# The masks of one row group in four go from VectorE to ScalarE and GpSimd, with a new order of loads and some moved steps

## The diff under test

- Of each tile's four banks of scores VectorE masks three. For the fourth ScalarE copies the scores from PSUM into `probs`, and GpSimd multiplies them there by the mask, in place. The heads wait for both; the next scores of this bank wait for the copy.
- Loads: `w_q`, `w_k` and `w_vb` have a semaphore each; the sync engine waits for the first sequence's rows before it issues the rest. The index tile is doubled, and GpSimd gathers the second sequence right behind the first.
- The first sequence's bias and statistics go row by row as the rows land, with the splits of `w_q` and `w_k` between them. The second sequence's statistics come first in its step on VectorE, and its normalisation on ScalarE comes ahead of the values.
- In every step VectorE does the last `attn_out` ahead of `gate_rank`, and ScalarE does `take_aw` ahead of the copy of the second half of q.

```diff
+GM = GROUPS - 1
...
-        idx = sb("idx", [P, T], U32)
+        idx = [sb(f"idx{i}", [P, T], U32) for i in range(2)]
...
-                for i, w in enumerate((w_q, w_k)):
-                    sp.dma_start(w_raw[:, i], w.rearrange("(k p) m -> p k m", p=P)).then_inc(qk_loaded, 16)
+                sp.dma_start(w_raw[:, 0], w_q.rearrange("(k p) m -> p k m", p=P)).then_inc(wq_loaded, 16)
+                sp.dma_start(w_raw[:, 1], w_k.rearrange("(k p) m -> p k m", p=P)).then_inc(wk_loaded, 16)
+                sp.dma_start(wvb_raw, w_vb.rearrange("(k p) m -> p k m", p=P)).then_inc(wvb_loaded, 16)
+                for t in range(T):
+                    sp.wait_ge(first_rows[t], 16)
+                sp.dma_start(headmask[:], headmask_in).then_inc(norm_loaded, 16)
+                sp.dma_start(halves[:], halves_in).then_inc(norm_loaded, 16)
                 for dst, src in loads:
                     sp.dma_start(dst, src).then_inc(loaded, 16)
...
                 pool.wait_ge(idx_loaded, 16)
                 gather(Seq(0, 0))
+                gather(Seq(0, 1))
                 nc.gpsimd.memset(gate[:], 1.0)
                 nc.gpsimd.memset(aw[:], 1.0).then_inc(pool_set, 1)
                 pool.wait_ge(pool_set, 1)
-                nc.gpsimd.memset(vz[0][:], 0.0)
-                nc.gpsimd.memset(vz[1][:], 0.0).then_inc(pad_set, 1)
-                pool.wait_ge(pad_set, 1)
...
+                def mask(b, t):
+
+                    pool.wait_ge(score_copied, b.at(T, t + 1))
+                    nc.gpsimd.tensor_tensor(
+                        probs[t % 2][:, GM].rearrange("p m e l -> p (m e) l"),
+                        probs[t % 2][:, GM].rearrange("p m e l -> p (m e) l"),
+                        causal[:].unsqueeze(1).broadcast_to([P, KH * 2, P]), ALU.mult).then_inc(masked_pool, 1)
+
                 def run(n, a, b, c):
-                    if n and not is_first(n):
+                    if n and not is_first(n) and not is_second(n):
                         gather(n)
+                    if b:
+                        if is_first(b):
+                            pool.wait_ge(loaded, LOADED)
+                        mask(b, 0)
                     if a:
                         square_low(a, 0)
                         square_low(a, 1)
-                    if n and not is_first(n):
+                    if b:
+                        mask(b, 1)
+                    if n and not is_first(n) and not is_second(n):
                         add_bias(n)
+                    if b:
+                        mask(b, 2)
                     if a:
                         if is_first(a):
-                            pool.wait_ge(loaded, LOADED)
+                            pool.wait_ge(norm_loaded, 16 * 2)
                         halve_q(a, 0)
                         halve_q(a, 1)
                     if n:
                         norm_1(n)
+                    if n and is_first(n):
+                        add_bias(Seq(0, 1))
+                        nc.gpsimd.memset(vz[0][:], 0.0)
+                        nc.gpsimd.memset(vz[1][:], 0.0).then_inc(pad_set, 1)
+                        pool.wait_ge(pad_set, 1)
+                    if b:
+                        mask(b, 3)
                     if a:
                         scale_v(a)
...
+                def copy_scores(b, t):
+
+                    act.wait_ge(scored, b.at(T * GROUPS, GROUPS * (t + 1)))
+                    wait_for(act, oT_ready, b.at(T, t - 1))
+                    nc.scalar.activation(probs[t % 2][:, GM].rearrange("p m e l -> p (m e l)"),
+                                         score[:, GM].rearrange("p m e l -> p (m e l)"), ACT.Copy) \
+                        .then_inc(score_copied, 1)
...
                         square_high(a, 1)
+                    if b:
+                        copy_scores(b, 0)
+                    if a:
                         take_kT(a, 1)
                     if c:
                         take_y(c, 0)
                     if a:
-                        for t in range(T):
-                            take_k(a, t)
+                        take_k(a, 0)
+                        take_k(a, 1)
+                    if b:
+                        copy_scores(b, 1)
+                    if a:
+                        take_k(a, 2)
+                        take_k(a, 3)
+                    if n and not b:
+                        rstd_1(n)
+                        norm_1(n)
                     if c:
                         take_y(c, 1)
                     if a:
                         norm_q(a, 0)
+                    if b:
+                        copy_scores(b, 2)
+                    if a:
                         norm_q(a, 1)
                         take_v(a, 0)
                         take_v(a, 1)
                         take_v(a, 2)
-                    if n:
+                    if n and b:
                         rstd_1(n)
                         norm_1(n)
+                    if b:
+                        copy_scores(b, 3)
                     if a:
                         take_v(a, 3)
...
                     if n:
-                        take_q(n, 0)
-                        take_q(n, 1)
+                        square_q(n, 0)
+                        copy_q(n, 0)
+                        square_q(n, 1)
                     if c:
                         take_aw(c)
+                    if n:
+                        copy_q(n, 1)
...
                 def mask(b, t):
 
-                    for g in range(GROUPS):
+                    for g in range(GM):
                         dve.wait_ge(scored, b.at(T * GROUPS, GROUPS * t + g + 1))
...
-                        dve.wait_ge(bias_loaded, 16)
-                        dve.wait_ge(gathered, 16 * T)
-                        for t in range(T):
+                    for t in range(T):
+                        if is_first(n):
+
+                            if t == 0:
+                                dve.wait_ge(bias_loaded, 16)
+                                split_w(wq, 0, wq_loaded)
+                            if t == 2:
+                                split_w(wk, 1, wk_loaded)
+                            dve.wait_ge(first_rows[t], 16)
                             nc.vector.tensor_tensor(rows_[:, t, :], rows_[:, t, :], bias_tok[:],
                                                     ALU.add).then_inc(rows_ready, 1)
-                    for t in range(T):
                         dve.wait_ge(rows_ready, n.at(T, t + 1))
                         last = nc.vector.bn_stats(st1[:, t, :], rows_[:, t, :])
...
                     if a and is_first(a):
-                        dve.wait_ge(loaded, LOADED)
+                        dve.wait_ge(norm_loaded, 16 * 2)
...
+                        stats_1(n)
...
-                    if n:
+                    if n and not (a and is_first(a)):
                         stats_1(n)
...
                         gate_a(c)
+                    if b:
+                        attn_out(b, 3)
+                    if c:
                         gate_rank(c)
-                    if b:
-                        attn_out(b, 3)
-                    if c:
                         gate_b(c)
...
-                    wait_for(pe, masked, b.at(T * GROUPS, GROUPS * t))
+                    wait_for(pe, masked, b.at(T * GM, GM * t))
+                    wait_for(pe, score_copied, b.at(T, t))
...
-                    pe.wait_ge(masked, b.at(T * GROUPS, GROUPS * (t + 1)))
+                    pe.wait_ge(masked, b.at(T * GM, GM * (t + 1)))
+                    pe.wait_ge(masked_pool, b.at(T, t + 1))
...
-                    if b:
-                        pe.wait_ge(masked, b.at(T * GROUPS, GROUPS * (T - 1) + t + 1))
+                    if b and t < GM:
+                        pe.wait_ge(masked, b.at(T * GM, GM * (T - 1) + t + 1))
+                    elif b:
+                        pe.wait_ge(score_copied, b.at(T, T))
```

More of the change, by code:

```diff
@@ L68, in is_first, with is_second, is_third @@
     return isinstance(seq.number, int) and seq.number == 0
+def is_second(seq):
+    return isinstance(seq.number, int) and seq.number == 1
+def is_third(seq):
+    return isinstance(seq.number, int) and seq.number == 2
 def wait_for(engine, semaphore, value):
@@ L214, in build @@
         ident_loaded = sem("ident_loaded")
-        qk_loaded = sem("qk_loaded")
+        wq_loaded = sem("wq_loaded")
+        wk_loaded = sem("wk_loaded")
+        wvb_loaded = sem("wvb_loaded")
+        norm_loaded = sem("norm_loaded")
+        first_rows = [sem(f"first_rows{t}") for t in range(T)]
         gathered = sem("gathered")
@@ L273, in build @@
         masked = sem("masked")
+        score_copied = sem("score_copied")
+        masked_pool = sem("masked_pool")
         attn_ready = sem("attn_ready")
@@ L299, in build @@
         out_t = out.rearrange("(s t p) d -> s p t d", s=SEQS, t=T)
-        loads = [(wvb_raw, w_vb.rearrange("(k p) m -> p k m", p=P)), (causal[:], causal_in),
```

(50 more changed lines are left out.)

## The program it belongs to

```python
h = table.T[tokens] + tok_bias
x = layernorm(h)
q, k = l2norm(x @ Wq), l2norm(x @ Wk)             # by head, 16 heads of 16
v = x @ Wv
beta = sigmoid(x @ Wb + bb)
scores = einsum('blhd,bthd->bhlt', q, k) * beta   # beta of the key's position
scores = scores * tril(ones(L, L))
h = h + einsum('bhlt,bthe->blhe', scores, v).reshape(B, L, D) @ Wo
x = layernorm(h)
gate = softmax(x @ router_W.T + router_b)
w = gate where among the top 2, else 0;  w = w / (sum(w) + 1e-6)
h = h + x @ base_W.T + base_b + (x @ shared_A.T) @ shared_B.T \
      + sum over e of w[e] * ((x @ routed_A[e].T) @ routed_B[e].T)
```

## Where the time went without the edit

| | before |
|---|---|
| time, median of 3 runs | 632.58 us (631.44 to 632.91) |
| profiled execution | 629.3 us, span 627.3 us |
| TensorE (PE) busy | 567.0 us, 90% |
| VectorE (DVE) busy | 491.8 us, 78% |
| ScalarE (ACT) busy | 314.4 us, 50% |
| GpSimd (POOL) busy | 256.2 us, 41% |
| masks (L609) | 256 of 684 ns: 159.0 us on DVE |
| projection (L1001), idle of PE ahead of it | 7.1 us, ended by DVE attnT (L620) |
| chain that ended last | PE 65%, DVE 24%, issue 6%, ACT 2% |

### One profiled run, no edit

One profiled execution on the slowest core, in us unless ns is written; L12 is line 12 of the kernel. 1 busy time (PEld: TensorE's weight loads), 2 busy tenths in 40 slices (PEclk: granted clock), 3 DMA queues, 4 the chain that ended last, 5 costly groups with the idle time before them and its releaser, 6 DMA issues.

```text
span 627.3 us, 16492 instructions
## 1 busy us (share of the span) xinstructions
PE 567.0 (90%) x5888; PEld 452.1 (72%) x5888; DVE 491.8 (78%) x1214; ACT 314.4 (50%) x753; POOL 256.2 (41%) x340
## 2 busy tenths in 40 slices
PE   0678999999999999999999999999999999996765
PEld 0556768787877878787877878787877878784654
DVE  2256789797979889797979889797979889777653
ACT  0474564655555554655555564655555564632020
POOL 4468263617254453717254452707254452301000
PEclk9989999999999999999999999999999999999987
DMA  5101010202020010202020010202010010101010
GB/s 159 36 1 36 2 36 1 69 2 68 2 68 0 24 43 0 67 0 67 0 63 4 20 47 0 67 0 67 0 57 10 17 50 0 34 2 34 2 34 33
DMA packets 14509, 19.16 MB, mean 31 GB/s; under 512 B 2337, under 2 KB 12434, under 8 KB 14482
## 3 DMA queue, kind: packets, MB, share of 16 engines
q1 hardware_dynamic: 11410, 10.40, 5.0%
q0 software_dynamic: 3072, 8.39, 4.6%
HBM read 10.39 MB, written 8.39 MB: 30 GB/s over the span
## 4 chain that ended last, share of the span: by engine, by line
PE 65%; DVE 24%; issue 6%; ACT 2%; DMA 1%; POOL 1%; DVEq 0%; POOLq 0%; ACTq 0%
PE score L947 11%; DVE probs L609 9%; PE front L900 8%; PE attn L1001 8%; PE attn L990 8%; PE front L914 7%; PE score L1035 6%; PE score L1042 5%; PE attn L984 3%; DVE above L672 2%; PE attn L961 2%; DVE above L682 2%; DVE kn L720 2%; PE front L934 1%; PE cps L1021 1%
## 5 line engine op out<-in xcount | busy, mean ns | idle before, releaser
L609 DVE TENSOR_TENSOR probs<-score,causal 128x512 f32<-128x512 f32 x256 | 159.0, 684 | 31.0 <-PE score L947 28.7
L400 POOL TENSOR_TENSOR vz<-vraw,vscale 128x256 f32<-128x256 f32 x64 | 44.8, 730 | 102.7 <-DVE vscale L736 99.1
L1001 PE MATMUL attn<-wo,attnT 128*128 128x256 f32 x256 | 70.9, 399 | 7.1 <-DVE attnT L620 7.1
L345 POOL DMA_INDIRECT rows<-table_in,idx x64 | 62.5, 977 | 27.8 <-issue 14.6
L382 POOL TENSOR_SCALAR xn<-rows,rstd,nmr 128x256 f32<-128x256 f32 x32 | 17.4, 549 | 138.1 <-DVE nmr L760 138.1
L990 PE MATMUL attn<-probs,vz 128*32 128x128 f32 x2048 | 69.2, 275 | 5.1 <-DVE state L627 4.7
L947 PE MATMUL score<-qeo,kT 32*128 32x256 f32 x1024 | 73.3, 400 | 0.0
L990 PEld LDWEIGHTS attn<-probs,vz 128*32 128x32 f32 x2048 | 52.5, 109 | 16.7 <-issue 16.7
L1001 PEld LDWEIGHTS attn<-wo,attnT 128*128 128x128 f32 x256 | 43.4, 189 | 28.1 <-DVE attnT L620 13.8
L372 POOL TENSOR_TENSOR qsq_low<-rq,qsq_high 128x512 fp32r<-128x512 f32 x32 | 40.4, 1284 | 39.7 <-ACT qsq_high L469 39.6
L947 PEld LDWEIGHTS score<-qeo,kT 32*128 32x128 f32 x1024 | 46.2, 184 | 12.0 <-issue 9.5
(11 more groups left out here) (109 smaller groups left out, 1307.8 us busy)
## 6 DMA issues: line engine op xcount, KB each, us to landing
result<-h SPq DMA_DIRECT2D x15, 512.0 KB, 2.9
rows<-table_in,idx POOLq DMA_INDIRECT x64
result<-h SPq DMA_DIRECT2D x4, 128.0 KB, 1.7
wff_raw<-w_ff_in SPq DMA_DIRECT2D x1, 374.0 KB
vraw<-w_vb_in SPq DMA_DIRECT2D x1, 272.0 KB
ksq<-w_q_in SPq DMA_DIRECT2D x1, 256.0 KB, 3.5
ksq<-w_k_in SPq DMA_DIRECT2D x1, 256.0 KB, 3.8
wo<-w_o_in SPq DMA_DIRECT2D x1, 256.0 KB
```

The lines of the kernel that those rows point to most:

```text
L345: nc.gpsimd.indirect_dma_start(out=rows[n.parity][:, t, :], out_offset=None, in_=table, in_offset=bass.IndirectOffsetOnAxis(ap=idx[:, t:t ...
L400: nc.gpsimd.tensor_tensor(v_heads(vz[a.parity], t, 0, PAIRS), v3, s3, ALU.mult) \
L609: nc.vector.tensor_tensor(probs[t % 2][:, g].rearrange("p m e l -> p (m e) l"), score[:, g].rearrange("p m e l -> p (m e) l"), causal[:].u ...
L1001: mm = nc.tensor.matmul(tok, attnT[t % 2][:, m, :], wo[:, m, :], start=(m == 0), stop=(m == KH - 1))
```

## Forecast, written ahead of the run

The prediction took TensorE to set the time in the steady state; 8 us there, 4 and 2 us in the fill and 1 us in the drain sum to 15: 632.6 - 15 = 617.6, predicted 618 us, range 610 to 626.

## On the chip

The kernel now needs 1.2% less time.

The full change takes 624.9 us (median of four runs, 622.99 to 627.38); the kernel before, run beside it, took 632.75 us. The ratio is 0.988 (95% interval 0.984 to 0.992): 7.8 us faster, 1.2%. The time lies within the range of the prediction, but the gain is half of the 15 us that its sum had.

A forecast was written before the change was run, and what follows sets the result against it.

The forecast's parts named there:

- TensorE sets the time, and a steady step wins 0.6 us: Steady state: TensorE busy 34.57 of 35.40 us per sequence; 0.6 us won over some 14 sequences, 8 us.
- The moved attention output: Before the last projection of a sequence: attention output ahead of the rank steps wins about 0.4 us a sequence.
- the masks win 0.2 to 0.3 us of this: Before a sequence's first heads: of 0.62 us mask taken from VectorE, only 0.2 to 0.3 us is won.
- The forecast chain of ScalarE's copy and GpSimd's product: First tile, steady state: scores done at 328.4, copy about 329.1, product 330.4, ahead of the heads at 331.49.
- a stretching against VectorE: GpSimd products: second half of the strongest way to slower, 1.6 us lost per sequence, 640 us; slower 0.05.
- the fill wins 6 us: Fill: first transposes earlier, 4 us won, and second sequence's statistics ahead of its queries, 2 us.
- The first transposes: Fill: rows ready by 13, first transposes at 15 instead of 19.03, 4 us won.
- its normalisation: Fill: GpSimd, issuing eight gathers in a row, frees itself at 14.5, ahead of the first transposes at 15.
- The second sequence's queries: Fill: second sequence's statistics come earlier, ahead of its queries at 43.22, 2 us won.
- The rival of the prediction, late products because GpSimd runs in order: GpSimd between the masks: low squares, bias, halving delay products; 1.6 us lost per sequence, 640 us; slower 0.05.
- the drain wins 1 us: Drain, at the end of the kernel: claimed to give 1 us of the sum.

## Review

### Why the change gave half of what the prediction's sum had

The main cause of the measured 7.8 us is one moved step. VectorE now computes the last attention output of each sequence ahead of the expert ranking instead of behind it. This edit alone, put into the kernel before, took a steady step (the time from one sequence to the next in the middle of the run) from 35.35 to 34.85 us and the whole kernel to 625.6 us, about the 624.9 us of the full change. Taken out of the full change, it put the step back to 35.29 us. In the profiled executions all else, masks, new fill and drain, sums to about nothing: the move alone is 3.2 us shorter than the kernel before, the full change 2.4. Whole times show this less sharply than steps. With the move taken out, the full change still took 627.1 us, 4.9 less than the kernel before beside it (ratio 0.992, 0.988 to 0.996), and its one trace, of the slowest of eight executions, doesn't show where. So what the other parts give in a whole time stays open between nothing and 5 us.

**Forecast: TensorE sets the time, and a steady step wins 0.6 us (8 us in all).** The size was right: 34.78 instead of 35.35 us over twelve steps, 6.9 us. The split was not, so that the sum came out is in part luck. The moved attention output was put at 0.4 us, TensorE's idle time of 7.1 us ahead of the projections over 16 sequences. But 3.1 of these 7.1 us lie in the drain; the largest wait of the kernel before is there:

```profile
567.30 1.13 PE L1001 MATMUL attn<-wo,attnT 128*128 128x256 f32 x4 [2.20 <-DVE attnT L620]
```

In a steady step the wait was 0.20 to 0.30 us. The move took it away and gave 0.50 alone: TensorE's busy time fell as well, from 34.57 to 34.32 us, and why it did is not shown. The move took the rank steps (1.2 us on VectorE) out of the way of the last projection; in the kernel before TensorE had queries to work on for most of that time.

**Forecast: the masks win 0.2 to 0.3 us of this.** That is the step that failed in the steady state. With all four masks on VectorE and all else of the change kept, the step was 34.75 us, against 34.78 with the masks moved. The forecast chain of ScalarE's copy and GpSimd's product came as costed: copy done at 326.35, product at 327.72 and heads at 328.39 without waiting. What was not costed is what the product pushes back on GpSimd. The low parts of the squared q, two GpSimd instructions, moved behind it and now lie across VectorE's two state additions. These took 2.46 us instead of 1.28 and ended 0.14 us after the squares did, at 330.38; the attention output and the first projection came late by what the heads had won. The additions of the kernel before, beside GpSimd's bias additions:

```profile
331.38 1.28 DVE L632 TENSOR_TENSOR state<-state 128x128 f32<-128x128 f32 x2
```

With the squares cut to a sixteenth the same additions took 0.69 us and the step was 34.57 us: the 0.2 us exist, and this collision took them. With all masks on VectorE TensorE waited 0.18 us for VectorE ahead of the first heads of a steady step and not at all ahead of the first projection. No run cut the squares in that kernel, so that the shorter squares give nothing by themselves is argued and not shown. The Trainium skill, on the page "SBUF — State Buffer", section "Who interferes with whom", says that a VectorE instruction with two inputs in SBUF contends with a GpSimd instruction that reads SBUF, and calls the ports that the two share an exclusive lock. The trace agrees: both inputs of the additions are in SBUF, one addition takes 0.29 us at its shortest and has a median of 1.18 us in the full change, and in the steady step each of the two ended about 0.15 us after one of the squares. The prediction named a stretching against VectorE, but only as a way to become slower, and not in the sum.

**Forecast: the fill wins 6 us.** This is the largest miss: at the second attention step's start the full change was 1.6 us behind the kernel before. Three things took it.
- The first transposes came at 16.15, against 15 forecast and 19.03 before: 2.9 us won, not 4. GpSimd's second four gathers and two memsets held its normalisation until 15.45, 0.95 us later than forecast.
- The second sequence's queries were won by 1.4 us only. ScalarE's normalisation of that sequence stands ahead of the square roots and of the values' copies, and waited there 1.71 us for the last of VectorE's statistics, which stands behind two clamps of the first sequence's norms. With it put back behind the values, the queries came at 40.21 instead of 41.82. Part of this is the clock: 0.62 from 36.5 to 41 us in the full change, 1.00 from 35 to 40 with the normalisation put back.
- In the first attention step GpSimd issued the next sequence's four row gathers, about 5 us, ahead of the first product. TensorE idled 2.83 us, its granted clock was 0.79 from 52 to 60, and the step took 33.24 instead of 30.24 us. With that one product on VectorE the first heads came at 51.11 instead of 54.03, the clock stayed at 1.00, the step took 29.91 us and the kernel 621.7 us. The rival of the prediction, late products because GpSimd runs in order, was right here and for this one step, and not in the steady ones.

**Forecast: the drain wins 1 us.** No row stood behind this term. The last but one step and the rest took 3.9 us more than before in the profiled executions. Their masks were shorter, but TensorE ran at its lower level, 1.2 GHz, in parts where it had run at 2.4 before. Below are the 4 us ahead of the eight low-rank matmuls of the last but one step, and the 4 us from their start, of the kernel after and then of the kernel before (after the busy times comes the granted clock):

```profile
core 0: us, PE busy (x) PEld busy (x) DVE busy (x) ACT busy (x) POOL busy (x), PEclk, DMA share, GB/s
559.64:563.64 4.00, 1.33 (x8) 0.73 (x7) 3.43 (x15) 0.65 (x2) 0.00 (x0) 0.94 0.00 0
563.64:567.64 4.00, 4.00 (x14) 2.81 (x16) 1.62 (x5) 2.44 (x6) 0.00 (x0) 0.50 0.00 0
```

```profile
566.33:570.33 4.00, 1.79 (x8) 1.17 (x9) 3.47 (x16) 0.65 (x2) 0.58 (x1) 1.00 0.00 0
570.33:574.33 4.00, 4.00 (x49) 3.09 (x50) 1.93 (x6) 2.44 (x6) 0.00 (x0) 1.00 0.16 51
```

These matmuls took 3.78 us instead of 1.99. TensorE was little busy ahead of them in both kernels (1.33 and 1.79 of 4 us), and only one lost its clock. No single edit explains it: the same matmuls took 3.55 us with the move alone, 2.93 with all masks on VectorE and 3.78 with the move taken out, so the clock fell there in those traces too. With the move alone the last but one step and the rest were 3.5 us longer than before as well. Why the clock fell is open: the kernel before has one trace, and whole executions of both kernels differ in their mean clock (0.967 to 0.977 in four of the full change, 0.970 to 0.986 in those of the kernel before).

### What to carry to other kernels

Where TensorE is nearly full, look for the step on the helper engine that it waits for last, and move that ahead of work that nobody is waiting for: here a few moved lines gave what the whole change gave. Work given to an idle engine isn't free though its own result comes in time: ask what it pushes back in that engine's order, and whether what is pushed back then meets an instruction of VectorE that reads two operands from SBUF. In a fill, long issues such as row gathers belong behind the first product that somebody waits for.

### What was not expected of the hardware

One small addition on VectorE (128x128, 0.29 us at the shortest) ran from 80.35 to 84.76 us in the run with the masks back on VectorE, until six tensor operations of GpSimd had ended; in the steady steps of the full change a pair of them took 2.46 us beside two such operations. And TensorE's granted clock fell to 0.50 in the drain of the full change after a stretch in which it was busy 1.33 of 4 us, while in the kernel before it stayed at 1.00 after 1.79 of 4; with the move taken out of the full change it fell to 0.50 at the same work after 1.90 of 4.
